# Two expert layers around an attention layer on one core: a buffer for each returned row block of the second layer, stores counted as they land, another order of the last adds

## The edit

Four things change. Constants: `DONE = 7` is new. The products of the shared expert lie behind seven experts' weights instead of six.

1. `returned` of the second layer has 96 buffers. To the 46 of before come 15 that are free when pair 55 is done (`at_edge`) and others free when all pairs are done (`at_end`). The waits of POOL follow: g12 to g27, every second one, for the pair of token tiles that held its buffer; g46 for `e_h` and `e_yp` at 56; g61 for `e_yp` at 64. No gather waits for an add.
2. A store is counted in `s_there` when it has itself landed, and `stored` and the attention layer wait for `end` and ST without the 4.
3. Of the four loads of the token columns two stay at pair 56 and two go behind the last store.
4. The adds behind the last tile: two columns, then the first product, and so on; the fourth product stands behind the adds of the fifth column instead of before those of the fourth.

```diff
--- before.py
+++ after.py
@@ -39,7 +39,7 @@
 AHEAD = 4, 8
 FILLS, FILL = 6, 8
 EARLY = 2
-GONE = 6
+GONE, DONE = 6, 7
 REST = TOPK - EARLY
 ADDS = REST + EARLY - 1
 RY = 2
@@ -243,11 +243,21 @@
                     returned = [back[:, i * H:(i + 1) * H] for i in range(NT)] + spared
                 else:
                     y = [sb(f"ey{u}", [P, 4 * H]) for u in range(RY)]
-                    products = GONE * WE
+                    products = DONE * WE
                     s1, *gTs = [w13[:, products + n * KS * TB:products + (n + 1) * KS * TB] for n in range(3)]
+                    reread = products + 3 * KS * TB
                     spare = (NB % RR + 1) * P
-                    again = [ring[:, a:a + KC * TB] for a in (spare, spare + KC * TB, SPAN + spare, 0)]
-                    returned = [back[:, i * H:(i + 1) * H] for i in (*range(NT, KEEP), *range(NT))] + spared
+                    again = [ring[:, SPAN + spare:SPAN + spare + KC * TB], ring[:, 0:KC * TB],
+                             *(w13[:, reread + n * KC * TB:reread + (n + 1) * KC * TB] for n in range(2))]
+                    at_edge = [part[:, a:a + H] for part, at, n in (
+                        (w13, GONE * WE, (DONE - GONE) * WE // H), (w2, GONE * H, DONE - GONE),
+                        (ring, spare, (SPAN + EDGE * P - spare) // H),
+                        (ring, SPAN + spare + KC * TB, (SPAN - spare - KC * TB) // H)) for a in range(at, at + n * H, H)]
+                    at_end = [part[:, a:a + H] for part, at, n in (
+                        (w2, DONE * H, E - DONE), (w13, reread + 2 * KC * TB, (E * WE - reread - 2 * KC * TB) // H)) for a in range(at, at + n * H, H)]
+                    returned = [back[:, i * H:(i + 1) * H] for i in (*range(NT, KEEP), *range(NT))] + spared + at_edge
+                    ENDED = len(returned)
+                    returned = (returned + at_end)[0:TOPK * NT]
 
                 slots, which = sb("slots", [P, NB], I32), sb("which", [P, 2 * ST], I32)
                 last_of_column = sb("lastcol", [P, 1], I32)
@@ -328,10 +338,7 @@
                             sp.wait_ge(e_y, done + m * 2 + 2)
                             sp.dma_start(y_table.rearrange("(p t) h -> p t h", t=ST)[:, bass.ds(m * 4, 4), :],
                                          y[u].rearrange("p (t h) -> p t h", h=H)).then_inc(s_yst[u], 16)
-                            if f == 1 or u > 0:
-                                sp.wait_ge(s_yst[(u - 1) % RY], (it + f * (NQ // 2 // RY) + (u > 0)) * 16)
-                            else:
-                                sp.wait_ge(s_yst[(u - 1) % RY], it * 16)
+                            sp.wait_ge(s_yst[u], (it + f * (NQ // 2 // RY) + 1) * 16)
                             sp.sem_inc(s_there, 4)
 
                         turns = NQ // 2 // RY - 2
@@ -352,14 +359,14 @@
                                          ).then_inc(s_here, 16)
                         else:
                             stored = columns_table.rearrange("p (k i t) -> p i k t", k=KC, t=TB)
-                            for it in range(T // TB):
+                            for it in range(2):
                                 sp.dma_start(again[it].rearrange("p (k t) -> p k t", k=KC), stored[:, it]).then_inc(s_again[it], 16)
                         for it in range(turns, turns + 2):
                             for u in range(RY):
                                 store(it, u)
-                        for u in range(RY):
-                            sp.wait_ge(s_yst[u], (f + 1) * (NQ // 2 // RY) * 16)
-                        sp.sem_inc(s_there, 4)
+                        if f == 1:
+                            for it in range(2, T // TB):
+                                sp.dma_start(again[it].rearrange("p (k t) -> p k t", k=KC), stored[:, it]).then_inc(s_again[it], 16)
                         if f == 1:
                             outs = out.rearrange("(q t p) h -> q p t h", q=4, p=P)
                             w = NT * H // 4
@@ -411,7 +418,7 @@
 
                             at = k * (NT // 4) + q
                             end = pool.value_load(last_of_column[at:at + 1, 0:1], min_val=1, max_val=ST)
-                            hold(pool, s_there, end + 4, s_held)
+                            hold(pool, s_there, end, s_held)
 
                         pool.wait_ge(s_known, 2)
                         for n in range(columns):
@@ -420,13 +427,18 @@
                                 g = n * NT + i
                                 if i % 4 == 0:
                                     stored(k, i // 4)
-                                if g == (KEEP - NT if f else 0):
-                                    pool.wait_ge(e_xp, read + NP)
+                                if f == 0 and g == 0:
+                                    pool.wait_ge(e_xp, NP)
+                                if f == 1 and KEEP - NT <= g < KEEP and g % 2 == 0:
+                                    pool.wait_ge(e_xp, read + NP - RX + (g - KEEP + NT) // 2 + 1)
                                 if g == (KEEP if f else NT):
                                     pool.wait_ge(e_h, done + GONE * NT // 2)
                                     pool.wait_ge(e_yp, done + GONE * NT // 2)
-                                if g >= len(returned):
-                                    pool.wait_ge(s_add, g - len(returned) + 1)
+                                if f == 1 and g == KEEP + len(spared):
+                                    pool.wait_ge(e_h, done + NQ - EDGE)
+                                    pool.wait_ge(e_yp, done + NQ - EDGE)
+                                if f == 1 and g == ENDED:
+                                    pool.wait_ge(e_yp, done + NQ)
                                 if f == 0 and g % 2 == 0 and PACED + g // 2 <= NQ:
                                     pool.wait_ge(e_h, PACED + g // 2)
                                 pool.indirect_dma_start(
@@ -793,17 +805,17 @@
                                 for v in range(a, b):
                                     add_shared(v)
                             add_rows(0, 0)
+                            add_rows(1, 0)
                             product(0)
-                            add_rows(1, 0)
+                            add_rows(2, 0)
                             product(1)
-                            shared_of(0, 2, 2)
-                            add_rows(2, 2)
+                            shared_of(0, 2, 3)
+                            add_rows(3, 2)
                             product(2)
-                            shared_of(2, 4, 3)
+                            shared_of(2, 4, 4)
+                            add_rows(4, 4)
                             product(3)
-                            add_rows(3, 4)
-                            shared_of(4, 8, 4)
-                            add_rows(4, 8)
+                            shared_of(4, 8, 5)
                             add_rows(5, 8)
 
                     @block.tensor
@@ -1136,7 +1148,7 @@
                                                     half[:, 0:1].broadcast_to([P, at.stop - at.start]), ALU.pow
                                                     ).then_inc(root_ok, 1)
 
-                        pool.wait_ge(all_there, ST + 4)
+                        pool.wait_ge(all_there, ST)
                         for j in range(RB):
                             gather_rows(j, j % B)
                         for j in range(RB - 5, NT + 2):
```

## The computation

```python
x = x + 0.5 * ffn(layernorm(x))
x = x + attn(layernorm(x))
x = x + 0.5 * ffn(layernorm(x))

# ffn, for T = 2048 tokens, E = 32 experts with inner width 128, in 8 groups of 4
scores = softmax(x @ gate_weight.T)
# the 3 groups with the highest maximum stay, and of their 12 experts the 6 with the highest score
topk_weight, topk_idx = top_k(masked_scores, 6)
topk_weight = topk_weight / (topk_weight.sum(-1, keepdims=True) + 1e-20)
y = sum over experts e of combine[:, e] * ((silu(x @ w1[e].T) * (x @ w3[e].T)) @ w2[e].T)
shared = (silu(x @ sw1.T) * (x @ sw3.T)) @ sw2.T          # inner width 256
return y + shared
```

## The kernel as it stood

| | us |
|---|---|
| median of 3 runs | 855.82 (850.80 to 857.16) |
| the profiled execution, device time | 852.67 |
| its span in the profile | 850.9 |
| granted TensorE clock, mean over the span | 0.917 of full speed |

### Its profile

The page is one execution under the profiler, slowest core; times in us unless marked ns, Lnnn a source line. Parts: engine busy times, 40 slices in busy tenths (PEclk is TensorE's granted clock), DMA queues, the critical chain, the costliest instruction groups (busy, mean ns, idle before and its releaser), DMA issues. The chain is left out here.

```text
span 850.9 us, 16277 instructions
## 1 busy us (share of the span) xinstructions
PE 733.3 (86%) x4554; PEld 589.7 (69%) x4555; DVE 516.8 (61%) x1439; ACT 361.0 (42%) x799; POOL 469.9 (55%) x487
## 2 busy tenths in 40 slices
PE   5987999999999987999999682689999999998900
PEld 5556788888888645777777482568888888884600
DVE  5686864444422558899997468968444443236562
ACT  2251444444455314566666231634454445541100
POOL 4004755555246455888864340177765537738784
PEclk9988999999999999999999855579999999999965
DMA  6792476644346552222222032035654435673334
GB/s 217 286 386 96 122 264 216 255 156 165 135 138 214 204 200 84 86 76 76 82 80 103 1 137 99 13 103 173 197 170 154 164 140 178 204 251 98 89 99 143
DMA packets 43591, 128.80 MB, mean 151 GB/s; under 512 B 8432, under 2 KB 16784, under 8 KB 40720
## 3 DMA queue, kind: packets, MB, share of 16 engines
q1 hardware_dynamic: 25104, 77.76, 24.3%
q0 software_dynamic: 18432, 50.36, 20.2%
HBM read 78.80 MB, written 49.28 MB: 151 GB/s over the span
## 5 line engine op out<-in xcount | busy, mean ns | idle before, releaser
L405 POOL DMA_INDIRECT back<-token_table,slots x192 | 187.0, 974 | 193.8 <-DVE slots L662 95.8
L934 PE MATMUL bank<-w,xt 128*128 x1024 | 244.4, 382 | 1.0 <-issue 0.6
L934 PEld LDWEIGHTS bank<-w,xt 128*128 128x128 f32 x1024 | 188.1, 191 | 24.6 <-issue 2.2
L710 DVE TENSOR_TENSOR mids<-mids,bank 128x256 f32<-128x256 f32 x128 | 53.8, 420 | 179.7 <-ACT mids L481 179.7
L954 PE MATMUL bank<-w,mids 128*128 x512 | 132.7, 382 | 0.1
L432 POOL DMA_INDIRECT back<-slot_table,combine x76 | 82.5, 1085 | 63.7 <-PE bank L934 22.1
L504 ACT COPY xt<-ring 128x256 f32 x256 | 91.2, 407 | 41.2 <-DVE ring L700 41.2
L954 PEld LDWEIGHTS bank<-w,mids 128*128 128x128 f32 x512 | 87.4, 190 | 9.1 <-issue 2.4
L481 ACT ACTIVATE mids<-bank 128x256 f32<-128x256 f32 x128 | 49.1, 384 | 102.4 <-PE bank L934 100.0
L700 DVE COPY ring<-bank 128x512 f32 (+1 forms) x96 | 66.3, 691 | 37.3 <-PE bank L924 36.3
L201 POOL DMA_INDIRECT ring<-slot_table,combine x64 | 65.3, 1020 | 27.1 <-issue 17.4
(11 more groups left out here) (208 smaller groups left out, 1098.5 us busy)
## 6 DMA issues: line engine op xcount, KB each, us to landing
slot_table<-gT SPq DMA_DIRECT2D x32, 512.0 KB
slot_table<-ey SPq DMA_DIRECT2D x32, 512.0 KB
w<-in_w SPq DMA_DIRECT2D x12, 1024.0 KB, 17.0
slot_table<-w SPq DMA_DIRECT2D x6, 1024.0 KB, 5.5
token_table<-back SPq DMA_DIRECT2D x8, 512.0 KB, 2.9
back<-token_table,slots POOLq DMA_INDIRECT x192, 2.8
x<-in_x SPq DMA_DIRECT2D x4, 512.0 KB, 6.0
turn_a<-in_turn SPq DMA_DIRECT2D x4, 512.0 KB, 3.5
```

The source lines that it names most:

```text
L405: pool.indirect_dma_start(out=rows[q % RX][:, a * H:(a + 1) * H], out_offset=None, in_=table, in_offset=bass.IndirectOffsetOnAxis(ap=slots ...
L710: nc.vector.tensor_tensor(two(eg[u % 2][:, :]), two(es[u % 2][:, :]), part(u, 1), ALU.mult).then_inc(e_g, 1)
L934: last = nc.tensor.matmul(bH[u % 2][:, a * 2 * I:(a + 1) * 2 * I], xt[u % 2][:, a * H + k * P:a * H + (k + 1) * P], w13[:, bass.ds(expert[ ...
```

## Measured

The kernel now needs 1.2% less time.

The changed kernel takes 843.08 us (median of 4 runs, 839.65 to 845.79), the kernel before 853.83 us (median of 4, 850.80 to 857.16): a ratio of 0.9875, with a 95% interval of 0.9846 to 0.9903 (a ratio here is not that of the two medians, but differs from it by no more than 0.2%). That is 10.8 us less, against 9.6 forecast, and the forecast time of 846.2 us is 3.1 us too high.

The account below looks back on a forecast made before the run. POOL's 96 gathers of returned rows set the end; earlier start -4.1, buffers -10.4, adds' order +4.4, layer 0 +0.3 gave about -9.8, rounded to -9.6: 846.2 us from 855.82, range 838.5 to 853.

Parts of the forecast that it names:

- The bound and the buffers: Behind the second layer's last tile: POOL's gathers set the end; with 96 buffers none waits for an add, -10.4 us.
- g12's old wait: Second layer's gathers: waiting for all 48 pairs would put g12 at 706.2 us; the finer wait keeps 2 us.
- The count: Second layer: counting each store when it has landed lets gather g4 start 4.1 us earlier, at 696.1 us.
- the tiles worked out from the routing: Second layer's later gathers: largest tiles of columns 3, 4, 5 are 103, 107, 111, so their stores land in time.
- The forecast of +0.3: End of layer 0's loop: the last store may start 0.3 us late, bounds 0 to 1.
- covered by the period of 6.5 us against 2.8: Expert loop: SyncE's wait for its own store costs nothing, as stores are 6.5 us apart and land in 2.8.
- The rival with the fills: Layer 0's first six turns: fills moved behind store landings make ScalarE, then TensorE, stand; +8, 864 us, chance 0.03.
- The reads of the token columns: Second loop's end: two loads moved behind the last store gain 0 to 0.5 us, 0 taken.
- The adds' order: Behind the second loop: one run of 32 adds costs POOL 9.4 us, three of 16 9.3; 19.4 against 15.0, +4.4.
- The formula: Gathers under a run of adds: the third lasts until 0.83 us after the run; loss L + 0.83 + 0.30 - f - 3 x 1.264.
- TensorE's side: Shared expert behind the second loop: second input product 3 us later, fourth behind column 4's adds, all off the path.
- The sum: Whole kernel: g95 at 830.5 instead of 840.62 us, -10.1, with layer 0 about -9.8, rounded to -9.6; 846.2 us.

Follow-up runs that it names:

- e3: Changed kernel with the old store count and old order of adds, leaving the 96 buffers, their waits and the moved loads; 846.40 us, ratio 0.9907.
- e9: Kernel before with only the new count of stores (counted when landed, no 4 tiles more); 854.05 us, ratio 1.0013.
- e1: Changed kernel with the old count of stores in both layers; 846.50 us, ratio 0.9938 to the kernel before.
- e0: The changed kernel itself run again, for a second trace; 842.56 us, ratio 0.9877 to the kernel before.
- e2: Changed kernel with the old order of adds and shared products; 840.89 us, ratio 0.9855 to the kernel before.
- e11: Kernel before with only the new order of the adds; 856.34 us, ratio 1.0050.
- e4: Changed kernel with the old count of stores in layer 0 alone; 839.49 us, ratio 0.9844 to the kernel before.
- e10: Changed kernel with layer 0's fills issued right behind the store, ahead of the wait for its landing; 839.62 us, ratio 0.9848 to the kernel before.
- e5: Changed kernel with the second layer's first two columns' adds reading PSUM instead of returned rows (a probe); 836.96 us, ratio 0.9801 to the kernel before.
- e6: Changed kernel with the first two columns' adds moved into the second loop's last 14 pairs, later columns moved up; 838.72 us, ratio 0.9805 to the kernel before.
- e8: Changed kernel with two columns' adds inside the second loop and the old count in layer 0; 834.45 us, ratio 0.9785 to the kernel before.
- e7: Changed kernel with a 0.69 us copy out of PSUM behind every eight adds of the long run; 838.99 us in a single run.

## Afterwards

### Why the prediction was right, and where it wasn't

- **The bound and the buffers.** Right. POOL's stream of gathers ends last before and after, and g46's 10.4 us went away whole; the fine waits bind nowhere (0.31 us at most). e3, at 0.9907 against 0.9875, shows that this part brings most of the gain. That g12's old wait would have taken part of the earlier start is seen in e9, 2.6 us against the 2 forecast.
- **The count.** 4.1 us forecast, 3.8 to 3.9 measured (g4 at -68.2 instead of -64.35 us) in all nine kernels that have the buffers and the count in the second layer. These times are counted back from the loop's end, which the moved loads bring 0.3 to 0.5 us forward; with the loads alike, the count makes 4.3 to 4.4 us (e1 against e0, e2 against e3, e9 against before). No gather waited for a count behind g4, as the tiles worked out from the routing said.
- **Layer 0.** The forecast of +0.3 was the mis-sized term: +1.3 to +2.1. The step that failed is "covered by the period of 6.5 us against 2.8": it looked at the store and its buffer, and not at what stands behind the waiting instruction on SyncE, the fill, and what the fill then meets, two loads of expert numbers on which TensorE stands (2.32 us together instead of 0.95). The rival with the fills had the right place and the wrong victim: ScalarE never waited for a store in layer 0's loop.
- **The reads of the token columns.** 0 taken, 0 to 0.5 forecast. With all four loads at pair 56 ScalarE waited 2.3 to 2.5 us for a store's landing near the loop's end and TensorE 0.2 to 0.4 us after it (before, e9, e11); with two there, not at all (after, e3, e1) or 0.9 us without a stop of TensorE (e0). g4 lies 0.3 to 0.5 us nearer to the loop's end for it (e3 and e1 against before and e11).
- **The adds' order.** +4.4 forecast (19.4 us held against 15.0). The mechanism was right: one gather is held to the end of the long run. The term was mis-sized, 19.4 us for 13.6: 7.61 us for the held gather where "about 10" was expected (9.98 in e1, 9.20 in e4, 7.61 in e0 and 7.62 in e10), and the three runs of 16 held 2.5, 0.9 and 2.8 us instead of 3.1 each. The formula takes the third gather of a run as the held one, and often it was a later one. In all 13.6 to 18.0 us were held with the new order and 96 buffers (after, e0, e1, e4, e10) and 14.4 to 16.5 with the old one (before, e2, e3, e9), so the order costs 0.8 us at the mean of these (16.1 against 15.3), inside the scatter. Against that stands e11, slower than before by 3.4 us in the medians, with an interval that lies wholly above 1, so the order alone isn't free in that kernel; its one trace doesn't show where.
- **TensorE's side.** The second input product started 12.51 us behind the loop's end instead of 9.46: 3.05 us later, 3 forecast; it took 8.98 us at a mixed clock, as before's 8.80. It stayed off the path. The fourth product came behind column 4's adds, at 816.76 us.
- **The sum** came out at the right span because two errors and a scatter cancelled: 5.8 us less held than forecast and the loop 1.0 us shorter, against 1.8 us more in layer 0, 0.3 us less from g4, and 4.8 us in the two stretches that vary with the granted clock. That g95 started at 830.88 us, where 830.5 was forecast, is luck of the same kind: g4 started at 702.27 us instead of 696.1, and 5.8 us less were lost behind it.
- **The Trainium skill's rule** (SBUF — State Buffer, Who interferes with whom): that an instruction with two SBUF inputs contends and one with a single one doesn't, e5 bears out (0.96 us for each gather against 7.61 for one). That the loser is blocked only until that one instruction ends, it doesn't: an add lasts 0.48 us.

### What to carry to other kernels

When a stream of gathers sets the end, give each its own buffer first: an earlier start is worth nothing while a later gather waits for a buffer (e9 against e2). A run of adds with two operands in SBUF can hold a gather until the run breaks, so spread such adds over idle places of another stage (e6, e8). Before putting a wait into a queue, look at what is issued behind it and what that then meets: here a fill that starts 3 us later meets the loads into TensorE's registers.

### What the runs showed of the hardware

- A gather issued by POOL needs 0.96 us with VectorE idle or with VectorE reading one operand from PSUM. Under adds that read two operands from SBUF it took 0.95 to 1.3 us or was held for up to 9.98 us. All 51 gathers over 1.5 us under a run of adds behind the second loop, in thirteen traces (e7's apart), end 0.83 or 0.84 us behind the run's last add; a pause of 0.69 us between such adds let it end.
- Which gather of a run is held varies: the third to start under it in 37 of the 51, in others the fourth (10) or the fifth (4); in five runs of 16 adds five gathers started and all passed.
- A load of expert numbers from SBUF into TensorE's registers takes 0.33 to 0.35 or 0.59 us in layer 0's loop from 174 us on, behind the last fill, and 0.9 to 2.1 us when it starts 1.1 to 3.0 us behind a 1 MB fill (fourteen traces).
- Ahead of the first expert loop and in the attention layer one and the same code took up to 3.4 us more or less from trace to trace, with the granted clock. The same eight matmuls took 3.68 us at a granted clock of 0.50 (from 62.66 us, after) and 3.02 us at 0.63 (from 62.47 us, before). A spread of this size hides single parts of a change of 10 us.
